# First layer norm and the evacuation of key and query projections on other engines, with the rotations one projection later

### Which function is being tuned?

```python
def _layernorm(x, axis=-1, eps=1e-5):
    m = jnp.mean(x, axis=axis, keepdims=True)
    v = jnp.var(x, axis=axis, keepdims=True)
    return (x - m) / jnp.sqrt(v + eps)

# _L0_attn_ref(h, ...), H=16 heads, G=4 key groups, DQ=128, T=4096, D=2048
q = (h @ Wq).reshape(N, t, H, DQ).transpose(0, 2, 1, 3)
k = (h @ Wk).reshape(N, t, G, DQ).transpose(0, 2, 1, 3)
v = (h @ Wv).reshape(N, t, G, DV).transpose(0, 2, 1, 3)
q = _rope(q); k = _rope(k)            # x*cos + rot(x)*sin
scores = einsum('bhtd,bhsd->bhts', q, repeat(k, 4)) + alibi
scores = 30.0 * jnp.tanh(scores / math.sqrt(DQ) / 30.0)
probs = softmax(where(causal, scores, -inf))
ctx = einsum('bhts,bhsd->bhtd', probs, repeat(v, 4))
return ctx @ Wo + bo

# layer
x = x + _L0_attn_ref(_layernorm(x), Wq, Wk, Wv, Wo, bo)
x = x + _L0_ffn_ref(_layernorm(x), w_gate_up, w_proj)
```

### Which lines change?

- The normalisation of a tile (`scale`) leaves ScalarE's list and becomes a `tensor_scalar` with multiply and add in GpSimd's list, directly behind `small` in the prologue and at the same steps as before in attention.
- The copy of K and Q pieces out of their banks leaves ScalarE's list. It becomes a `tensor_copy` (`unturned`) in VectorE's list: one piece ahead of `turned` in the prologue, and at the head of the next step, ahead of `bias`, in attention. V pieces stay on ScalarE.
- In attention TensorE rotates a piece behind the projection that follows it (or, where no projection follows in the next step, in that step ahead of context). Before, it rotated all pieces of a step ahead of the next step's projections.

```diff
--- before.py
+++ after.py
@@ -552,14 +552,16 @@
     rotate(before)
     scores(0)
     scores(1)
+    before = None
     for k in range(NS):
         if k + 2 < NS:
             scores(k + 2)
-        if k:
-            for p in FILL[k - 1]:
-                rotate(p)
-        for p in FILL[k]:
-            project(p)
+        for p in FILL[k] or [None]:
+            if p:
+                project(p)
+            if before:
+                rotate(before)
+            before = p
         context(k)
 
     def block_sum(k):
@@ -670,18 +672,6 @@
 def act_program(e, P):
     s, b = P.s, P.b
 
-    def scale(t):
-
-        u, i = divmod(t, 2)
-        e.wait_ge(s["lnsm"], 4 * u + 4)
-        if t >= 2:
-            e.wait_ge(s[f"tr{i}"], 16 * u)
-            if t % 4 == 2:
-                e.wait_ge(s["qin"], 16 * (t // 4 + 1))
-        ls = b[f"lns{u % 2}"]
-        e.activation(out=b[f"ln{i}"][:], in_=b[f"xt{i}"][:], func=AF.Identity, scale=ls[:, i:i + 1], bias=ls[:, 2 + i:3 + i]
-                     ).then_inc(s["lnout"], 1)
-
     def evacuate(p):
         kind, a, c = p
         bank = bank_of(p)
@@ -689,26 +679,10 @@
             e.wait_ge(s["vmm"], a + 1)
             e.activation(out=b["vtm"][:, a * GW:(a + 1) * GW], in_=part(P, bank, 0, 512), func=AF.Copy
                          ).then_inc(s["vevac"], 1)
-        elif kind in "KQ":
-            r = ROPED[p]
-            if kind == "K":
-                e.wait_ge(s["kmm"], G * a + c + 1)
-            else:
-                e.wait_ge(s["qmm"], H * a + c + 1)
-            if r >= 2:
-                e.wait_ge(s["rot"], r - 1)
-                e.wait_ge(s["t1"], r - 1)
-            e.activation(out=b[f"raw_{r % 2}"][:], in_=part(P, bank, 0, 256), func=AF.Copy).then_inc(s["raw"], 1)
-
-    for u in range(2):
-        scale(2 * u)
-        scale(2 * u + 1)
+
     for u in range(4):
         for p in kv_pieces(u):
             evacuate(p)
-        if u < 3:
-            scale(2 * u + 4)
-            scale(2 * u + 5)
     for p in PRO[24:]:
         evacuate(p)
     e.wait_ge(s["const"], 112)
@@ -727,8 +701,6 @@
         if k:
             for q in FILL[k - 1]:
                 evacuate(q)
-        for t in LN_SCALE.get(k, []):
-            scale(t)
 
     def weight_parts(k):
 
@@ -814,6 +786,19 @@
         e.wait_ge(s["bnst"], 4 * t + 4)
         e.bn_aggr(out=b[f"mv{u % 2}"][:, 2 * i:2 * i + 2], in_=b[f"bst{i}"][:]).then_inc(s["mv"], 1)
 
+    def unturned(p):
+
+        kind, a, c = p
+        r = ROPED[p]
+        if kind == "K":
+            e.wait_ge(s["kmm"], G * a + c + 1)
+        else:
+            e.wait_ge(s["qmm"], H * a + c + 1)
+        if r >= 2:
+            e.wait_ge(s["rot"], r - 1)
+            e.wait_ge(s["t1"], r - 1)
+        e.tensor_copy(b[f"raw_{r % 2}"][:], part(P, bank_of(p), 0, 256)).then_inc(s["raw"], 1)
+
     def turned(p):
 
         kind, a, c = p
@@ -885,16 +870,24 @@
     for u in range(4):
         statistics(2 * u + 2)
         statistics(2 * u + 3)
-        for p in kv_pieces(u):
-            if p[0] == "K":
-                turned(p)
-    for p in PRO[24:]:
-        turned(p)
+        unturned(("K", u, 0))
+        for c in range(G):
+            if c + 1 < G:
+                unturned(("K", u, c + 1))
+            turned(("K", u, c))
+    unturned(PRO[24])
+    unturned(PRO[25])
+    turned(PRO[24])
+    turned(PRO[25])
     e.wait_ge(s["const"], 112)
     bias(0)
     bias(1)
     causal(0)
     for k in range(NS):
+        if k:
+            for p in FILL[k - 1]:
+                if p[0] in "KQ":
+                    unturned(p)
         if k + 2 < NS:
             bias(k + 2)
         if k:
@@ -1083,6 +1076,19 @@
         e.wait_ge(s["lnsm"], 4 * u + 3)
         e.tensor_tensor(ls[:, 2:4], v[:], ls[:, 0:2], ALU.mult).then_inc(s["lnsm"], 1)
 
+    def scale(t):
+
+        u, i = divmod(t, 2)
+        if i == 0:
+            e.wait_ge(s["lnsm"], 4 * u + 4)
+        if t >= 2:
+            e.wait_ge(s[f"tr{i}"], 16 * u)
+            if t % 4 == 2:
+                e.wait_ge(s["qin"], 16 * (t // 4 + 1))
+        ls = b[f"lns{u % 2}"]
+        e.tensor_scalar(b[f"ln{i}"][:], b[f"xt{i}"][:], ls[:, i:i + 1], ls[:, 2 + i:3 + i], ALU.mult, ALU.add
+                        ).then_inc(s["lnout"], 1)
+
     def rope(p):
 
         kind, a, c = p
@@ -1119,8 +1125,12 @@
         load_wq(n)
     e.wait_ge(s["lnsm0"], 1)
     small(0)
+    scale(0)
+    scale(1)
     for u in range(4):
         small(u + 1)
+        scale(2 * u + 2)
+        scale(2 * u + 3)
         for p in kv_pieces(u):
             if p[0] == "K":
                 rope(p)
@@ -1136,6 +1146,8 @@
                     load_wo(p[1] + 4)
         for u in LN_SMALL.get(k, []):
             small(u)
+        for t in LN_SCALE.get(k, []):
+            scale(t)
         if k == QFIRST[3] + 1:
             e.wait_ge(s["kmm"], G * NU)
             for dc in range(4):
```

### What did one profiled run look like?

How to read it: one execution, slowest core, us unless ns; L and a number is a source line. 1 busy time by engine, 2 the same in 40 slices (tenths; PEclk the granted TensorE clock), 3 DMA queues, 4 the chain that set the end, 5 groups by cost and what they waited for, 6 DMA issues and landing times.

```text
span 2680.8 us, 41495 instructions; the slowest of 8 cores (2657.6 to 2680.8 us)
## 1 busy us (share of the span) xinstructions
PE 2341.0 (87%) x13760; PEld 1347.2 (50%) x13760; DVE 2001.4 (75%) x2122; ACT 1700.1 (63%) x1484; POOL 396.1 (15%) x611
## 2 busy tenths in 40 slices
PE   0776778877886887878899999999999999999999
PEld 0555556666674565633344444444444444444444
DVE  1345557666665566647898998989898899999996
ACT  0243556777887788874566666666666666555553
POOL 1343323322231111000000000000000000000000
PEclk9998989988999999999899999999999999999999
DMA  9797997885446654066344444444444445555552
GB/s 194 164 142 109 139 128 105 127 120 91 56 49 107 133 76 64 25 150 130 56 71 71 71 72 72 76 72 73 71 72 71 71 75 107 111 113 107 118 110 56
DMA packets 289472, 256.26 MB, mean 96 GB/s; under 512 B 222704, under 2 KB 241520, under 8 KB 285168
## 3 DMA queue, kind: packets, MB, share of 16 engines
q0 software_dynamic: 167904, 153.11, 40.6%
q1 hardware_dynamic: 121360, 100.49, 15.4%
HBM read 365.76 MB, written 19.92 MB: 144 GB/s over the span
## 4 chain that ended last, share of the span: by engine, by line
PE 67%; ACT 9%; DVE 7%; issue 7%; DMA 4%; SPq 3%; POOL 1%; DVEq 0%; ACTq 0%; POOLq 0%
PE pq L631 32%; PE pq L661 16%; ACT u L721 4%; ACT p L726 3%; DMA lnfm<-ln 2%; SPq L1191 2%; DVE u L846 2%; DVE bst L812 2%; PE pq L518 2%; PE pf6t L476 1%; PE pf4t L538 1%; PE pf5t L538 1%; DVE rec L868 1%; PE pf7t L476 1%; PE pf7t L493 1%
## 5 line engine op out<-in xcount | busy, mean ns | idle before, releaser
L631 PE MATMUL pq<-ln2x,aw 128*128 128x512 bf16 x4096 | 920.1, 380 | 11.5 <-DVE ln2x L990 9.8
L631 PEld LDWEIGHTS pq<-ln2x,aw 128*128 128x128 bf16 x4096 | 401.3, 98 | 471.8 <-issue 20.0
L740 ACT ACTIVATE aw<-raw 128x2048 bf16<-128x2048 bf16 x192 | 402.6, 2097 | 280.6 <-PE pq L661 179.6
L846 DVE SCALAR_TENSOR_TENSOR u<-dq_sb,pq 128x1024 f32<-128x1024 f32 x320 | 355.1, 1111 | 263.1 <-PE pq L518 184.8
L661 PE MATMUL pq<-hn,aw 128*128 128x512 bf16 x2048 | 452.5, 379 | 0.0
L922 DVE TENSOR_REDUCE wsum<-raw 128x128 f32<-128x2048 bf16 x192 | 437.6, 2279 | 0.0
L744 ACT ACTIVATE sg<-raw 128x2048 bf16<-128x2048 bf16 x192 | 398.1, 2073 | 3.8 <-DVE aw L951 3.7
L721 ACT ACTIVATE u<-u,abias_sb 128x1024 f32<-128x1024 f32 x320 | 337.3, 1054 | 71.2 <-DVE u L846 70.6
L726 ACT ACTIVATE p<-u 128x1024 bf16<-128x1024 f32 x320 | 310.8, 971 | 47.9 <-ACT u L721 1.3
L661 PEld LDWEIGHTS pq<-hn,aw 128*128 128x128 bf16 x2048 | 200.6, 98 | 227.9
L1148 POOL DMA_DIRECT2D raw<-wt x192 | 101.5, 529 | 1368.9 <-ACT sg L744 871.9
(11 more groups left out here) (117 smaller groups left out, 2478.8 us busy)
## 6 DMA issues: line engine op xcount, KB each, us to landing
raw<-wt POOLq DMA_DIRECT2D x192, 512.0 KB, 5.1
xt<-x_all SPq DMA_DIRECT2D x32, 1024.0 KB, 6.7
wqh<-wq POOLq DMA_DIRECT2D x64, 512.0 KB, 7.0
wob<-wo POOLq DMA_DIRECT2D x28, 512.0 KB, 9.3
x1s<-x1h SPq DMA_DIRECT2D x32, 256.0 KB, 4.8
x1l<-x1s SPq DMA_DIRECT2D x16, 512.0 KB, 5.1
out_fm<-obuf SPq DMA_DIRECT2D x32, 256.0 KB, 3.4
x1h<-x_ofm SPq DMA_DIRECT2D x4, 1024.0 KB, 28.0
```

The costliest lines, as they stand in the source:

```text
L631: m = e.matmul(pf(P, g % 4), chunk(P, blk, c), ln2x(P, c, tc), start=(c == 0), stop=(c == DC - 1))
L740: e.activation(out=b[f"aw{k % 4}"][:].rearrange("p (q r j) -> p q r j", q=4, r=4), in_=w4, func=AF.Abs, scale=2.0).then_inc(s["wabs"], 1)
L846: e.scalar_tensor_tensor(b[f"u{k % 2}"][:, 0:4 * w].rearrange("p (i n) -> p i n", i=4), b["dq_sb"][:].rearrange("p (i n) -> p i n", i=4)[: ...
```

### What were the times without the change?

| what | value |
|---|---|
| time, median of 3 | 2680.82 us (lowest 2673.45) |
| the profiled execution's own time | 2682.34 us |
| its span on the slowest core | 2680.8 us |
| TensorE matmul busy | 2341.0 us (87%) |
| VectorE busy | 2001.4 us (75%) |
| ScalarE busy | 1700.1 us (63%) |
| GpSimd busy | 396.1 us (15%) |
| start of the last `rec` of attention | 1166.6 us |

### What happened to the run time?

The edit cost 1.0% of the run time.

The changed kernel took 2711.18 us (median) against 2680.82 us before; the ratio is 1.0105 with a 95% interval of 1.0086 to 1.0123, so it is slower by about 1%. The cores spread from 2685.8 to 2709.6 us at a granted clock of 0.966 to 0.973 over the whole program, as before (0.969 to 0.973).

A forecast was written before the change was run, and what follows sets the result against it. No engine was taken as saturated for long in projections and attention; each step passes between engines, so TensorE's idle time bounds the gain. 30 + 5 + 5 - 5 = 35 us takes 2681 to 2646 us, range 2605 to 2685.

The forecast's parts named there:

- ScalarE falls from 375 to 318 us in the stretch of 490 us: Second and third query groups: 16 normalisations and 64 evacuations, 57 us, leave ScalarE, which falls to about 318 of 490 us.
- The wait for the small statistics in front of ScalarE's normalisations is removed: Projections and attention: ScalarE no longer waits for GpSimd's small statistics, 100.6 us in all, of little worth in the opening.
- a better overlap brings 30 us back in groups 2 and 3: Second and third query groups: 30 us come back from TensorE's 87 idle us, as it is already busy 403 of 490.
- GpSimd needs 2.5 to 4.5 us for a tile, which costs 5 us: Chain to the transposed tiles, 8 units of two tiles: slower normalisation on GpSimd costs 4 to 16 us, taken as 5.
- The copies cost VectorE 0.35 us each, 45 us in all, and it has room: VectorE gets 128 copies at 0.35 us, 45 us in all, 22 in the stretch, rising to about 350 of 490 us.
- A rotation that no longer stands between a copy and the next projection saves time: TensorE in attention: same work with fewer waits; the larger rotation wait is 18.7 us, the larger context wait 18.8 us.
- 5 us gained in each of the first and the last group: First and last query groups of attention: 5 us gained in each, beside the 30 us of the second and third.
- The strongest way to the other side: Early units: GpSimd takes 5.8 us per tile (59 us), VectorE gives nothing back, 2740 us; slower by over 2% given 0.07.
- Its half sentence on VectorE waiting in program order: Part of the 2740 us case: VectorE, now waiting in program order, gives nothing back; no separate size or chance.

### Why was the prediction wrong?

The prediction said 2646 us, in a range of 2605 to 2685, and the kernel took 2711 us. (Group 1 below means the first 32 steps of attention; groups 2 to 4 are the 64, 96 and 128 steps behind them.) The prediction had the relief of ScalarE right and took the new places of the copies and the rotations as neutral or as a gain; both were losses.

The main cause is that the copy of each key and query piece out of its bank went into VectorE's list, where the rotation and, behind it, the context on TensorE have to wait for its turn. In a ladder of kernels, each with its ratio to the kernel before: 2681 us before; with the normalisation alone on GpSimd 2651 (0.989); with the copies on VectorE as well 2688 (1.0028); with the later rotations as well 2708 (1.0105). The step of 37 us is larger than what the first step gained. It is waiting more than work: when VectorE instead made 128 additional copies of the same 0.42 us for which nobody waited, the kernel took 2658 to 2659 us, so the load is worth 7 to 10 us.

Point by point:

- *ScalarE falls from 375 to 318 us in the stretch of 490 us.* It measured 321 us. Right, though the stretch held 14 normalisations where 16 were counted.
- *The wait for the small statistics in front of ScalarE's normalisations is removed (100.6 us, little of it of worth in the opening), and a better overlap brings 30 us back in groups 2 and 3.* The move of the normalisation alone brought 17 and 14 us in these two groups, and 30 us in all (ratio 0.989), and it was the whole gain. That the number met the forecast is in part luck: the 30 us were forecast for all three parts together, and named beside them were TensorE's waits in front of rotation and context (18.7 and 18.8 us), of which the first grew with the change to 33.5 us.
- *GpSimd needs 2.5 to 4.5 us for a tile, which costs 5 us.* It needed 2.05 us, as long as ScalarE (2.09); the estimate had a row only for an addition of two inputs. Opening and group 1 together grew by 3 us with this move alone, which is near the forecast 5 by luck: the instruction was not slower, and two profiles of kernels with the same lists in group 1 differed by 5 us there. The Trainium skill's page "GPSIMD Engine Reference", section "Engine selection", calls operations with one input roughly line-rate on GpSimd and those with two about twice as slow as on VectorE. For one input the trace agrees: 2.05 us for 2048 columns is 1.0 ns for each, against 2.9 ns for each in the addition of two inputs (0.73 us for 256). By that page the prediction's estimate would have been nearer.
- *The copies cost VectorE 0.35 us each, 45 us in all, and it has room.* They took 0.42 us, 54 us in all. It had room: as pure load they cost 7 to 10 us. But this was the step that failed. The prediction priced a copy by its duration and put the wait for it at nothing. In the order of VectorE's list a query piece's copy stands behind the end of the head before (reciprocal 1.75 us, output 0.42 us) and at times behind 2.5 us of statistics. In groups 2 to 4 it began 0.5 to 0.9 us behind the end of its projection while it was on ScalarE (normalisation alone moved), and 2.0 to 2.1 us behind it on VectorE. TensorE's waits for copies in front of rotations were 27 us over the attention before, 13 us with the normalisation alone on GpSimd, and 93 us with copies on VectorE and rotations as before.
- *Moving the copy up in the list would mend it* was not forecast but is the natural next thought. With a query piece's copy ahead of the reciprocal in groups 2 to 4, it gave back 5 to 9 us of the 37. TensorE's waits for copies went down from 77 to 30 us there, and VectorE then waited 33 us for the query projections.
- *A rotation that no longer stands between a copy and the next projection saves time.* It cost some 20 us on top of the copies (ratios 1.0028 and 1.0105), nearly all of it in group 1, which took 194 us without and 219 us with it, and 6 us on the kernel before (1.0021). The step overlooked that in a step with two projections the first piece is now rotated inside the step, while VectorE has its copy in the next round of its list. With these inner rotations taken out, group 1 fell from 219 to 205 us and the kernel to 2693 us. For the other 11 us in group 1 the waits are known and no run isolates them: a query piece's sine product and its sum on GpSimd come later, so that TensorE's scores waited 23 us instead of 13 and its projections 15 instead of 6 for a free bank, less 9 us of waiting for transposed tiles.
- *5 us gained in each of the first and the last group.* The first lost 40 us, the last 5. Of the 40, some 11 stand as TensorE's busy time (146 us against 135), about 5 of them by a granted clock of 0.87 against 0.91; what lowered it is not shown.

The strongest way to the other side that the prediction named (GpSimd at 5.8 us per tile, 2740 us) did not happen. Its half sentence on VectorE waiting in program order was the true rival, and it should have been the priced one.

### What carries over to other kernels?

Work moved from one in-order engine to another is priced by two things: its duration, and what stands in front of it in the new list at the moment its consumer wants it. Read the old and new neighbours before the busy shares; here 7 to 10 us of load came with 27 to 30 us of waiting. Parts of a change that were made together can have opposite signs, and the one that takes a blocking wait, and the work behind it, off an engine in the chain (here ScalarE, which waited for statistics in the middle of attention) may be the only one worth keeping: alone it was 1.1% faster.

### What did the runs show of the hardware?

GpSimd's normalisations stretch VectorE's masks. With the normalisation on ScalarE a mask took 0.42 us and at most 0.91 on the slowest core; in the kernel with only the normalisation moved to GpSimd the row of the slowest core reads (minimum, median and maximum in ns):

```profile
L838 DVE TENSOR_TENSOR p<-p,mask_sb x128: 360/424/2590, 158.6 to 1132.6; 128x512 bf16<-128x512 bf16 x128
```

On that core 5 of 128 masks took over 0.95 us, and each of them overlapped a normalisation on GpSimd; all masks together grew from 58 to 68 us. On the other cores it was 5 to 7 masks, and a mask that overlapped nothing on GpSimd never took over 0.43 us in this kernel. The Trainium skill's page "SBUF — State Buffer", section "Who interferes with whom", says that a VectorE instruction with two SBUF inputs contends with a GpSimd instruction that reads SBUF, and the mask is one; the trace agrees. The 10 us are time of VectorE's; what they cost the kernel no run isolates, and the move gained 30 us with them.
